# One program for setup, class row, two tokenizers and two attentions, with the key projection folded into the queries

### What is the reference?

```python
def tok(x, ...):
    xn = x * scale + shift
    y = conv_general_dilated(xn, conv_w, SAME, feature_group_count=C) + conv_b
    return einsum('bnc,dc->bnd', y.reshape(B, C, H * W).transpose(0, 2, 1), lin_w) + lin_b

def attn(x, Wq, bq, Wk, bk, Wv, bv):
    Q, K, V = x @ Wq + bq, x @ Wk + bk, x @ Wv + bv
    return softmax(Q @ K.T / sqrt(256)) @ V

h = tok(x)                                   # (2, 4096, 256)
h = concatenate([cls_tok, h], axis=1)        # (2, 4097, 256)
h = h + attn(layernorm(h))
h = h + moe_top1(layernorm(h))               # 8 experts of 256 -> 1024 -> 256, capacity 1.25 T / 8
```

### Which lines change?

Setup, class row, both tokenizers and both attentions become one block, with instruction lists interleaved by hand for each engine and semaphores that count on from image to image. The first pixels' batch norm and first strip's taps of the second image are put into the last steps of the first attention, and the attention's closing steps between the second tokenizer's stages. TensorE makes one matrix out of the two weights at the start, the queries go through it, and the layer-normed rows themselves, scaled and split, serve as keys; the terms of the biases become a number per query row, added by VectorE around the maximum and made by eight more matmuls of two columns per block of queries. ScalarE does the layer norm in place of VectorE. VectorE makes the values' low parts straight from PSUM, and GpSimd only those of the queries. The rows have two buffers, and the ring of scores has 32 units. The small vectors come in one transfer, packed ahead of the launch.

```diff
-SLOTS = LEAD + 2
+SLOTS = LEAD + 3
 RING = 4
-CLS_STEP = 13
+CLS_STEP = 16
 STEPS = TOTAL + LEAD + 18
-SCORE, SHIFT, MISC = 2, 5, 7
+SCORES, SHIFTS, MISC = (2, 3, 6), (5, 7), 4
 ROWS8 = QB // IMG
 UPPER = 3
+UP, PROJ, TURN = 2, 4, 6
 PW = IMG + 2
 VW = D + 1
 ROW = 2 * D + 1
...
+def setup_tensor(nc, g, s, pe):
+    ps = g.ps
+    pe.wait_ge(s.qkv_in, 16 * 3)
+    for i in range(DC):
+        cols = slice(i * P, (i + 1) * P)
+        for e in range(DC):
+            nc.tensor.matmul(ps[:, PROJ + i, 0:D], g.w_raw[:, 0, e, cols], g.w_raw[:, 1, e], start=e == 0,
+                             stop=e == DC - 1)
...
+def tok_rows(nc, g, s, dve, z, i):
+    dve.wait_ge(s.lin, z.I + i + 1)
+    if i == 0:
+        wait(dve, s.p_lo2, z.V)
+    wait(dve, s.h_out[i % 2], (z.b * (NQB // 2) + i // 2) * 16)
+    wait(dve, s.a, z.I + i - 1)
+    for u in range(2):
+        nc.vector.tensor_tensor(g.h[:, i % 2, 2 * u:2 * u + 2], g.ps[:, u].rearrange("p (t d) -> p t d", d=D),
+                                g.lin_b[:].unsqueeze(1).to_broadcast((P, 2, D)), ALU.add)
+    dve.drain().then_inc(s.h_made, 1)
...
+def tok_moments(nc, g, s, dve, z, i):
+    wait(dve, s.a, z.I + i)
+    stats(nc, dve, g, g.h[:, i % 2], SUB)
+    nc.vector.tensor_scalar(g.away[:], g.mv[:, :, 0], -1.0, None, ALU.mult)
+    dve.drain().then_inc(s.var, 1)
...
+def tok_root(nc, g, s, pool, z, i):
+    pool.wait_ge(s.var, z.I + i + 1)
+    pool.tensor_tensor(g.rstd[:], g.var[:], g.expo[:, 0:SUB], ALU.pow)
+    pool.drain()
+    pool.tensor_tensor(g.away[:], g.away[:], g.rstd[:], ALU.mult).then_inc(s.rstd, 1)
...
+def tok_norm(nc, g, s, act, z, i):
+    act.wait_ge(s.rstd, z.I + i + 1)
+    wait(act, s.aT, z.I + i)
+    for t in range(SUB):
+        nc.scalar.activation(g.a[:, t], g.h[:, i % 2, t], ACT.Identity, scale=g.rstd[:, t:t + 1],
+                             bias=g.away[:, t:t + 1])
+    act.drain().then_inc(s.a, 1)
...
+def tok_high(nc, g, s, act, z, i):
+    act.wait_ge(s.aT, z.I + i + 1)
+    nc.scalar.activation(g.k_hi[:, :, block_cols(i)], g.ps[:, TURN:TURN + DC], ACT.Copy, scale=A_SCALE)\
+        .then_inc(s.a_hi, 1)
...
+def tok_low(nc, g, s, dve, z, i):
+    dve.wait_ge(s.a_hi, z.I + i + 1)
+    nc.vector.scalar_tensor_tensor(out=g.k_lo[:, :, block_cols(i)], in0=g.ps[:, TURN:TURN + DC], scalar=A_SCALE,
+                                   in1=g.k_hi[:, :, block_cols(i)], op0=ALU.mult, op1=ALU.subtract)
+    dve.drain().then_inc(s.a_lo, 1)
...
+def tok_project_queries(nc, g, s, pe, z, i, c):
+    pe.wait_ge(s.a_lo, z.I + i + 1)
+    if i == 0:
+        pe.wait_ge(s.c_done, 1)
+        wait(pe, s.counted, z.N)
+    else:
+        pe.wait_ge(s.v_lo, (z.I + i - 1) * 2 + c + 1)
+    cols = slice(c * P, (c + 1) * P)
+    products(nc, g.ps[:, PROJ + c], [(g.w_hi[:, 0, q, cols], g.w_lo[:, 0, q, cols], g.k_hi[:, q, block_cols(i)],
+                                      g.k_lo[:, q, block_cols(i)]) for q in range(DC)]).then_inc(s.proj, 1)
...
+def tok_project_values(nc, g, s, pe, z, i, half):
+    pe.wait_ge(s.q_f, (z.I + i) * DC + half + 1)
+    for u in range(2):
+        t = i * SUB + 2 * half + u
+        keys = slice(t * P, (t + 1) * P)
+        mm = products(nc, g.ps[:, PROJ + half, u * D:(u + 1) * D],
+                      [(g.k_hi[:, q, keys], g.k_lo[:, q, keys], g.w_hi[:, 1, q], g.w_lo[:, 1, q]) for q in range(DC)])
+    mm.then_inc(s.proj, 1)
...
+def tok_queries(nc, g, s, act, z, i, c):
+    act.wait_ge(s.proj, (z.I + i) * 4 + c + 1)
+    wait(act, s.q_lo, (z.I + i - 1) * DC + c + 1)
+    nc.scalar.activation(g.p_f[:, c], g.ps[:, PROJ + c], ACT.Identity, scale=g.ratio[:, 0:1], bias=g.bq[:, c:c + 1])
+    act.drain().then_inc(s.q_f, 1)
+    nc.scalar.activation(g.q_hi[:, c, block_cols(i)], g.p_f[:, c], ACT.Copy).then_inc(s.q_hi, 1)
...
+def tok_values(nc, g, s, act, z, i, half):
+    t = i * SUB + 2 * half
+    act.wait_ge(s.proj, (z.I + i) * 4 + DC + half + 1)
+    nc.scalar.activation(g.v_hi[:, t:t + 2, 0:D], g.ps[:, PROJ + half].rearrange("p (t d) -> p t d", d=D),
+                         ACT.Copy, scale=g.ratio[:, 1:2]).then_inc(s.v_hi, 1)
...
+def tok_queries_low(nc, g, s, pool, z, i):
+    for c in range(DC):
+        pool.wait_ge(s.q_hi, (z.I + i) * DC + c + 1)
+        pool.tensor_tensor(g.q_lo[:, c, block_cols(i)], g.p_f[:, c], g.q_hi[:, c, block_cols(i)], ALU.subtract)\
+            .then_inc(s.q_lo, 1)
...
+def tok_values_low(nc, g, s, dve, z, i):
+    for half in range(2):
+        t = i * SUB + 2 * half
+        dve.wait_ge(s.v_hi, (z.I + i) * 2 + half + 1)
+        nc.vector.scalar_tensor_tensor(out=g.v_lo[:, t:t + 2], in0=g.ps[:, PROJ + half].rearrange(
+            "p (t d) -> p t d", d=D), scalar=g.ratio[:, 1:2], in1=g.v_hi[:, t:t + 2, 0:D],
+            op0=ALU.mult, op1=ALU.subtract).then_inc(s.v_lo, 1)
...
+    def key(j):
+        dve.wait_ge(s.ck_made, z.J + j + 1)
+        wait(dve, s.ck_exp, z.J + j)
+        nc.vector.reduce_sum(g.ck_s[:], ps[:, SHIFTS[j % 2], QA:QA + 8].rearrange("p (u h) -> p u h", h=2), axis=AX.X)
+        dve.drain().then_inc(s.ck_read, 1)
+        nc.vector.tensor_scalar(g.q_row[:], g.ck_s[:, 2:4], g.ratio[:, 2:3], g.both_s[:], ALU.mult, ALU.add)
+        dve.drain()
+        nc.vector.tensor_tensor(g.ck_s[:, 0:2], g.ck_s[:, 0:2], g.q_row[:], ALU.add)
+        dve.drain()
+    def shift(j):
+        dve.wait_ge(s.r_t, z.J + j + 1)
+        wait(dve, s.m_ps, z.J + j)
+        nc.vector.reduce_max(g.mq[:], ps[:, MISC].rearrange("p (u k) -> p u k", k=QA), axis=AX.X)
+        dve.drain()
+        nc.vector.tensor_tensor(g.mq[:], g.mq[:], g.q_row[:], ALU.add)
+        dve.drain()
+        nc.vector.tensor_tensor(g.mq[:], g.mq[:], g.ck_s[:, 0:2], ALU.max)
+        dve.drain()
+        nc.vector.tensor_scalar(g.mq[:], g.mq[:], g.lift[:], None, ALU.subtract)
+        dve.drain()
+        nc.vector.tensor_tensor(g.q_row[:], g.mq[:], g.q_row[:], ALU.subtract)
+        dve.drain()
+        for u in range(2):
+            nc.vector.tensor_scalar(g.diag[:, u * P:(u + 1) * P], g.ident[:], g.q_row[:, u:u + 1], None, ALU.mult)
+        dve.drain().then_inc(s.diag, 1)
+        nc.vector.tensor_tensor(g.ck_d[:], g.ck_s[:, 0:2], g.mq[:], ALU.subtract).then_inc(s.ck_sub, 1)
...
+    def class_key(j):
+        if j == 0:
+            pe.wait_ge(s.v_lo, (z.I + NQB) * 2)
+        wait(pe, s.sub, z.V + (j - 1) * UNITS)
+        for n, (x, xl, y) in enumerate(((g.q_hi, g.q_lo, g.c_k), (g.k_hi, g.k_lo, g.d_w))):
+            for u in range(2):
+                at = QA + 4 * n + 2 * u
+                out, m = ps[:, SHIFTS[j % 2], at:at + 2], 0
+                for c in range(DC):
+                    for part in (x, xl):
+                        mm = nc.tensor.matmul(out, part[:, c, j * QA + u * P:j * QA + (u + 1) * P], y[:, c],
+                                              start=m == 0, stop=m == 2 * DC - 1)
+                        m += 1
+        mm.then_inc(s.ck_made, 1)
...
+def tensor_program(nc, g, s, pe, Z):
+    for z in Z:
+        if z.b == 0:
+            tok_upper(nc, g, s, pe, z, 0)
+            setup_tensor(nc, g, s, pe)
+            tok_upper(nc, g, s, pe, z, 1)
+            tok_linear(nc, g, s, pe, z, 0)
+            tok_upper(nc, g, s, pe, z, 2)
+            setup_tensor_class_turn(nc, g, s, pe)
+            tok_linear(nc, g, s, pe, z, 1)
+            setup_tensor_class(nc, g, s, pe)
+            tok_turn(nc, g, s, pe, z, 0)
+            tok_upper(nc, g, s, pe, z, 3)
+            setup_tensor_class_wide(nc, g, s, pe)
+        else:
+            before = Z[z.b - 1]
+            tok_upper(nc, g, s, pe, z, 1)
+            tok_linear(nc, g, s, pe, z, 0)
+            for t in range(LAST_VALUE + 1, LAST_VALUE + 8):
+                att_tensor(nc, g, s, pe, before, t)
+            tok_upper(nc, g, s, pe, z, 2)
+            for t in range(LAST_VALUE + 8, LAST_VALUE + 10):
+                att_tensor(nc, g, s, pe, before, t)
+            tok_linear(nc, g, s, pe, z, 1)
+            tok_turn(nc, g, s, pe, z, 0)
+            tok_upper(nc, g, s, pe, z, 3)
+            for t in range(LAST_VALUE + 10, STEPS):
+                att_tensor(nc, g, s, pe, before, t)
+        for i in range(2, NQB):
+            if i > 2 and i + 1 < NQB:
+                tok_upper(nc, g, s, pe, z, i + 1)
+            tok_linear(nc, g, s, pe, z, i)
+            tok_project(nc, g, s, pe, z, i - 2)
+            tok_turn(nc, g, s, pe, z, i - 1)
+        att_tensor(nc, g, s, pe, z, 0)
+        tok_project(nc, g, s, pe, z, NQB - 2)
+        tok_turn(nc, g, s, pe, z, NQB - 1)
+        att_tensor(nc, g, s, pe, z, 1)
+        tok_project(nc, g, s, pe, z, NQB - 1)
+        if z.b + 1 < B:
+            for t in range(2, UPPER_STEP):
+                att_tensor(nc, g, s, pe, z, t)
+            tok_upper(nc, g, s, pe, Z[z.b + 1], 0)
+            for t in range(UPPER_STEP, LAST_VALUE + 1):
+                att_tensor(nc, g, s, pe, z, t)
+        else:
+            for t in range(2, STEPS):
+                att_tensor(nc, g, s, pe, z, t)
...
```

(294 more changed lines are left out.)

1222 lines of the change are left out of this document (567 added, 655 removed).

### Where does the old version spend its time?

The page is one execution under the profiler, slowest core; times in us unless marked ns, Lnnn a source line. Parts: engine busy times, 40 slices in busy tenths (PEclk is TensorE's granted clock), DMA queues, the critical chain, the costliest instruction groups (busy, mean ns, idle before and its releaser), DMA issues. The chain is left out here.

```text
span 2580.9 us, 50111 instructions
## 1 busy us (share of the span) xinstructions
PE 2288.8 (89%) x18646; PEld 1818.6 (70%) x18646; DVE 1732.7 (67%) x3311; ACT 1450.5 (56%) x2504; POOL 1071.6 (42%) x1011
## 2 busy tenths in 40 slices
PE   3879999999999994889999999999982988888886
PEld 1446888888888872446888888888872655555554
DVE  3893667766767664892666767767662777777765
ACT  2345566666666662344666666666661655544553
POOL 0243344444545460233344544445462334344432
PEclk9999999999999997999999999999995999999998
DMA  2000000100110012000000100010023132323311
GB/s 87 28 30 9 10 18 18 34 18 18 34 34 18 18 50 75 32 31 3 10 18 18 34 18 27 26 34 18 18 69 103 40 81 88 99 81 101 99 35 21
DMA packets 87769, 103.17 MB, mean 40 GB/s; under 512 B 30733, under 2 KB 65814, under 8 KB 87532
## 3 DMA queue, kind: packets, MB, share of 16 engines
q1 hardware_dynamic: 71980, 69.66, 9.2%
q0 software_dynamic: 13376, 30.34, 4.2%
q10 hardware_dynamic: 2176, 0.01, 0.0%
HBM read 59.14 MB, written 45.21 MB: 40 GB/s over the span
## 5 line engine op out<-in xcount | busy, mean ns | idle before, releaser
L681 PE MATMUL ps<-arena 128*128 128x256 f16 (+4 forms) x3136 | 896.8, 286 | 74.8 <-DVE arena L1624 42.4
L683 PE MATMUL ps<-arena 128*128 128x256 f16 (+4 forms) x3136 | 895.8, 286 | 0.0
L682 PE MATMUL ps<-arena 128*128 128x256 f16 (+4 forms) x3136 | 895.8, 286 | 0.0
L999 POOL TENSOR_TENSOR arena<-arena 128x512 f16<-128x512 f32 x512 | 557.9, 1093 | 675.1 <-ACT arena L1041 667.8
L1030 ACT ACTIVATE arena<-ps 128x512 f32<-128x512 f32 x512 | 306.0, 598 | 506.4 <-PE ps L683 504.7
L1195 PE MATMUL ps<-arena 128*128 128x257 f16 x2048 | 560.8, 274 | 10.3 <-ACTq L711 10.3
L1197 PE MATMUL ps<-arena 128*128 128x257 f16 x2048 | 557.8, 272 | 0.0
L1196 PE MATMUL ps<-arena 128*128 128x256 f16 x2048 | 557.3, 272 | 0.0
L1092 DVE TENSOR_TENSOR arena<-ps,arena 128x512 f32<-128x512 f32 x480 | 330.6, 689 | 328.7 <-ACT arena L1030 326.8
L681 PEld LDWEIGHTS ps<-arena 128*128 128x128 f16 (+1 forms) x3136 | 308.7, 98 | 178.8 <-issue 55.7
L1035 ACT ACTIVATE arena<-arena,score 128x512 f32<-128x512 f32 x512 | 365.5, 714 | 1.5 <-DVE arena L1080 1.3
(11 more groups left out here) (239 smaller groups left out, 2619.2 us busy)
## 6 DMA issues: line engine op xcount, KB each, us to landing
token_rows<-arena SPq DMA_DIRECT2D x16, 1026.0 KB
arena<-in_L_ffn_w SPq DMA_DIRECT2D x16, 1024.0 KB, 13.7
arena<-in_xT SPq DMA_DIRECT2D x16, 512.0 KB, 4.0
residual_rows<-arena SPq DMA_DIRECT2D x16, 512.0 KB, 2.9
...
arena<-token_rows,arena POOLq DMA_INDIRECT x88, 4.0
out_tokens<-arena POOLq DMA_INDIRECT x88
```

What stands on the lines that cost most here:

```text
L681: nc.tensor.matmul(out, x_hi, y_hi, start=start and i == 0, stop=False)
L682: nc.tensor.matmul(out, x_hi, y_lo, start=False, stop=False)
L683: last = nc.tensor.matmul(out, x_lo, y_hi, start=False, stop=stop and i == len(parts) - 1)
L999: pool.tensor_tensor(g.pl[:, v % RING], kept(v), g.ph[:, v % RING], ALU.subtract).then_inc(s.p_lo2, 1)
```

### How long did it take before?

| | before |
|---|---|
| median time | 2586.18 us |
| profiled execution, its own time | 2582.72 us |
| its span | 2580.9 us |
| PE (TensorE) busy | 2288.8 us (89%) |
| DVE (VectorE) busy | 1732.7 us (67%) |
| ACT (ScalarE) busy | 1450.5 us (56%) |
| POOL (GpSimd) busy | 1071.6 us (42%) |
| PE busy, 15.00 to 25.00 us | 0.00 of 10 us |
| PE busy, 270.00 to 910.00 us (first attention) | 638.64 of 640 us |
| PE busy, 960.00 to 970.00 us | 7.68 of 10 us |
| PE busy, 970.00 to 980.00 us | 4.67 of 10 us |
| PE busy, 980.00 to 990.00 us | 0.52 of 10 us |
| PE busy, 1170.00 to 1800.00 us (second attention) | 625.12 of 630 us |

### What was predicted before the run?

TensorE was taken to bound the attentions and VectorE to pace the tokenizers; start -25, seam -33, strips -40, clock -5 and class key with longer chain +18 sum to -85 us, so 2500 us, range 2460 to 2535.

### What happened to the run time?

Run time went down by 2.5%.

The changed kernel takes 2519.51 us (median of 4 runs, 2517.90 to 2524.47) beside 2584.86 us for the kernel before in the same comparison: a ratio of 0.9751, 95% interval 0.9734 to 0.9768, about 65 us less. It is faster, and 19.5 us behind the predicted 2500, inside the range.

The account below looks back on a forecast made before the run.

Parts of the forecast that it names:

- Strips: Tokenizer strips: fewer GpSimd low parts speed the taps, the period falls from 20 to about 17.5 us over 16 strips, 40 us.
- Start: Kernel start: taps begin near 15 us instead of near 40 us in one program, which gives about 25 us.
- Seam: Between the images: first strip's batch norm and taps inside the attention, closing steps under the tokenizer, 30 to 35 us off.
- A warmer clock at the attentions' start: Attentions' beginnings: a clock above the 0.67 seen at 225 us, worth about 5 us.
- The class key's doubled matmuls and the longer chain at each maximum: Attentions: doubled class-key matmuls and VectorE's longer chain at each block's maximum cost TensorE time, +18 us.
- The strongest way to the other side: Attentions: VectorE's longer chain makes TensorE wait about 6 us in each of 32 query blocks, 190 us, ending near 2675 us.

### Why was the prediction right in its direction and 20 us short in its size?

**The main cause.** About 36 of the 65 us come from GpSimd: it makes two fp16 low parts per tokenizer strip in place of six, and stops slowing VectorE's convolution taps, which set the strips' pace. In the kernel before, with four of the six operations cut to 16 columns (and the columns left out set to zero once per tokenizer), the time was 2553.9 us beside 2590.1 us, the 192 taps took 150.2 us in place of 179.2 us, and the twelve from 105 to 125 us 9.87 us in place of 12.04 us; in the changed kernel those of the same stretch take 9.93 us. The remaining 29 us are what the earlier start, the seam between the images without a block's end and overlapped, and 0.9 us a strip of open cause give, less what the attentions take back. The start was not run by itself, so its share is read from the two traces alone.

**Strips: 2.5 us less for each of 16, -40 us. The size was right, the way to it half right.** That GpSimd slows the taps was read correctly, and that TensorE's key projection doesn't pace a strip too: with its matmuls put back, the changed kernel's ratio to the kernel before was 0.9760 in place of 0.9751, and the strips stayed 17.0 us apart. TensorE had 7 idle us of 75 for them, and its clock rose from 0.93 to 1.00, so the run shows that the matmuls don't pace the strips, not that they cost nothing at any clock. But GpSimd has no low parts to make while the first three strips are convolved, and those gained nothing. The later strips gained more than assumed, 20.9 to 17.0 us. The two errors cancel, which is luck.

**Start: -25 us. The step that failed is the assumption that an earlier first tap is a gain kept.** The first tap came even earlier than assumed, at 18.6 in place of 49.1 us, 30 us. But the setup's weight bounds and scales now stand in VectorE's list between the taps of the first two strips, which start 20.6 us apart (18.62 to 39.22 us) where they were 9.1 us apart (49.05 to 58.11 us): 11.5 us went back, so about 19 us are left.

**Seam: -33 us beside the strips. The size was right there, but part of it was paid for in the blocks before.** From the sixteenth block's end to the next image's first it became 53.2 us shorter, of which 19.4 us are GpSimd's (the kernel before with GpSimd relieved shows 304.6 for 324.0 us), so 34 us are the seam's own, as assumed. But the blocks before it grew by 13.6 us, partly by the new image's first taps on TensorE: with the first attention run to its end ahead of the second image's first stages they are 4.9 us shorter. That interleaving is worth only 11 us by the times.

**A warmer clock at the attentions' start, -5 us. Wrong.** Around the first attention's beginning the granted clock is 0.67 over ten microseconds after the change as before it (175 to 185 us, with the last strip's projections among the first steps; before 225 to 235 us), and the mean over the span went from 0.957 to 0.951. The tokenizer's last strips still leave TensorE waiting, 5.63 busy of 10 us from 165 us on. With the key projection's matmuls put back TensorE was busy all of the 75 us from 75 to 150 us, where it is busy 67.9 us without them, and the clock from 175 to 185 us was 1.00.

**The class key's doubled matmuls and the longer chain at each maximum, +18 us. Too low, and put on the wrong blocks: the two attentions grew by 29 us, by the times at which their blocks of queries are finished.** The 26 blocks from the second to the fourteenth of each image cost 6.9 us together, about 0.27 us each; the 256 new matmuls of two columns take 10.8 us of TensorE's time. The cost lies in the last two blocks of each image, +13.6 us (some of it the new image's first taps on TensorE) and +8.2 us. There almost no scores are made any more, a block took 30 us in place of 44.5 us already before the change (59.2 us for two, 579.1 us for thirteen), and TensorE waits 5.0 and 5.4 us for VectorE's chain where it waited 1.2 us. Without the four new operations of that chain the changed kernel took 2508.0 us in place of 2518.7 us, so they are 10.7 of the 29 us.

**The strongest way to the other side**, a wait of 6 us in each of the 32 blocks of queries, came true in 2 of them: in each image's last blocks TensorE waits once for that chain, 5.0 and 5.4 us where it was 1.2 us in both. In the blocks before it the chain is hidden behind the steps that make scores and values together.
